# A factorization machine's sum over 50,000 features: eight rows a partition in one transfer, x as the stationary operand

## The chip, the cores and the metric

One core of a Trainium2 chip runs the kernel. The metric is the time of one execution on the device, in microseconds (us); less is better.

## The reference

```python
xf = x.astype(V.dtype)                 # x: 1024 x 50000 int32, here 0 or 1
xv = xf @ V                            # V: 50000 x 64 float32
sum_sq = jnp.sum(xv * xv, axis=-1)
sq_sum = xf @ jnp.sum(V * V, axis=-1)
second_order = 0.5 * (sum_sq - sq_sum)
linear = g_bias + xf @ bias            # bias: 50000 x 1
y = linear + second_order[:, None]     # 1024 x 1
```

x is 204.8 MB and is read once; V with its bias is 13 MB. Everything else is small.

## The kernel before

The sum over the 50,000 features (the contraction) is cut into 391 tiles of 128 features, which lie on the partitions. The host hands over x transposed (`x_t`, features by batch) and V with the bias as a 65th column. Two tiles make a chunk of x, 128 x 2048 int32 (1 MB, rows of 8192 bytes), four chunks a group of eight tiles, which has one load of V (`v_main`, 128 x 520 float32, rows of 2080 bytes). A loop body is two groups, so 8 chunks and 2 V loads; there are 24 bodies, and a tail of 7 tiles, in which the batch is taken in two halves of 512 (8 small chunks, the last of each half with 80 rows only).

Five queues work side by side and wait for each other by semaphores.

- SP issues every transfer. In the loop (L159 to L168) it waits until DVE has split the V group that a buffer held (L164), loads the next (L157), then waits for ACT to have converted a chunk (L167) and loads the next into its buffer (L154). Eight x buffers and two V buffers are in flight.
- ACT converts each chunk from int32 to bf16 (L225), after its landing, and after PE and DVE are done with the chunk that the bf16 buffer held before.
- DVE splits each V group (L271 to L297). V is written as the sum of three bf16 parts (high, mid, low), so that products with a whole number held exactly in bf16 keep float32's precision; the column c = bias - 0.5 * sum of V squared is split in the same way. All of it goes to `w_bf`, eleven instructions a group. DVE also takes a running maximum over the bits of every converted chunk (`check`, L311), from which the kernel learns at the end whether an x is 256 or more, so not exact in bf16.
- PE multiplies (L424): V's parts are the stationary operand, loaded as weights (128 columns of high and mid, 128 columns of low and c), x is the moving one, 512 batch columns at a time. Each tile has four matmuls, and four PSUM banks hold the sums: `acc_hm` and `acc_lc` for two halves of the batch, features of V on the partitions.

At the end (tail) ACT copies mid (L235) and c (L239) out of PSUM, DVE adds low, mid and high and squares (L361 to L365), PE sums the 64 squares and three c parts over the partitions by eight small matmuls for a half (`weigh`, L430), and ACT adds the global bias (L251). SP stores the 1024 results. DVE reduces the running maximum (L376), PE counts the flagged rows (L465), DVE copies the count (L381), and each engine loads it into a register (L468 on PE, for one) and branches (L192, L255, L385, L469): where the count is over zero, a second, exact float32 computation ("wide path") follows. With these inputs it never runs, and every engine jumps over its code. On PE that code is two unrolled bodies, the tail and the weighing.

The order of the work is the order in which each engine's program is written; there is no planner.

```python
sp.wait_ge(w_ready, (body - 1) * BODY_GROUPS + s + 1)
load_v(v_landed, body, s)
...
sp.wait_ge(x_converted, (body - 1) * BODY_CHUNKS + k + 1)
load_x(x_landed, body, k)
```

Of the kernel before, what the change touches and what calls it, by code (L numbers as in the profile page):

```python
# [6 lines left out]
ACT = mybir.ActivationFunctionType  # L7
# [11 lines left out]
BANK = 512  # L19
HALVES = BATCH // BANK  # L20
COLS = BATCH // P

GROUP = 8
CHUNK = 2
PER_GROUP = GROUP // CHUNK
BODY_GROUPS = 2
BODY_CHUNKS = BODY_GROUPS * PER_GROUP
TILES = -(-VOCAB // P)
BODIES = TILES // (GROUP * BODY_GROUPS)
GROUPS = BODIES * BODY_GROUPS  # L30
CHUNKS = GROUPS * PER_GROUP
TAIL = TILES - GROUPS * GROUP
TAIL_ROW = GROUPS * GROUP * P
LAST_ROWS = VOCAB - (TILES - 1) * P
# [3 lines left out]
FULL = TAIL - 1  # L38
PAIRS = [(t, min(2, FULL - t), P) for t in range(0, FULL, 2)]
TAIL_CHUNKS = [(h, *piece) for h in range(HALVES) for piece in (*PAIRS, (FULL, 1, LAST_ROWS))]  # L40
ALL_CHUNKS = CHUNKS + len(TAIL_CHUNKS)
FIRST_HALF_CHUNKS = ALL_CHUNKS - len(TAIL_CHUNKS) // HALVES
HALF_0_AFTER = FIRST_HALF_CHUNKS
HALF_CHUNKS = [FIRST_HALF_CHUNKS, ALL_CHUNKS]
assert HALVES == 2 and 1 < TAIL <= GROUP and CHUNK * BATCH >= 2 * BANK

WCOLS = 2 * P
C_AT = 3 * F
NPARTS = 3
PREP_STEPS = 10  # L50

# [5 lines left out]
def fm_kernel(nc, x_t, v_main, v_tail, g_bias, out):  # L57

    x_main = x_t[0:TAIL_ROW, :].rearrange("(c p j) b -> c p (j b)", p=P, j=CHUNK)
    x_full = x_t[TAIL_ROW:TAIL_ROW + FULL * P, :].rearrange("(t p) b -> p t b", p=P)
    x_last = x_t[TAIL_ROW + FULL * P:VOCAB, :]

    with ExitStack() as ctx:
# [6 lines left out]
        x_int = [sb(f"x_int{s}", [P, CHUNK * BATCH], I32) for s in range(BODY_CHUNKS)]  # L76
        x_bf = [sb(f"x_bf{s}", [P, CHUNK * BATCH], BF16) for s in range(BODY_CHUNKS)]
        v_raw = [sb(f"v_raw{s}", [P, GROUP * VB], F32) for s in range(BODY_GROUPS)]
        w_bf = [sb(f"w_bf{s}", [P, GROUP, WCOLS], BF16) for s in range(BODY_GROUPS)]
        v_raw_tail = sb("v_raw_tail", [P, TAIL * VB], F32)  # L80
        w_bf_tail = sb("w_bf_tail", [P, TAIL, WCOLS], BF16)
        v_sq = sb("v_sq", [P, GROUP, F], F32)
        v_rest = sb("v_rest", [P, GROUP, F], F32)
        v_sum = sb("v_sum", [P, GROUP], F32)
        c_full = sb("c_full", [P, GROUP], F32)
        c_rest = sb("c_rest", [P, GROUP], F32)
        top_bits = sb("top_bits", [P, CHUNK * BATCH], U16)
# [445 lines left out]
```

## Time and profile before

| | |
|---|---|
| time, median of 3 runs | 539.0 us (538.78, 539.0, 539.49) |
| profiled execution, span from first to last instruction | 537.0 us |
| time of that execution beyond its span | not recorded; the runs' median is 2.0 us above the span |
| bytes read from HBM | 217.8 MB |
| mean granted TensorE clock | 0.99 of full speed |

The profile lists for each engine how long it was busy, what ended each wait, and for the DMA engines what they moved. A share of busy time is a mean over the whole span. Where transfers are queued one behind the other, their pace is best seen in the engine that starts work at each landing, here ACT. Matmuls are pipelined: two that begin one behind the other overlap, so their pace is the time from start to start. PEld is PE's loading of the stationary operand, which can run beside a matmul.

### The profile page before, as it was taken

The numbers are of one execution on the slowest core, as the hardware profiler recorded it, in microseconds if no ns is written. First come the engines' busy times: TensorE is split into PE (matmuls) and PEld (weight loads), VectorE is DVE, ScalarE is ACT, GpSimd is POOL, SyncE is SP. The second block draws the span as 40 slices with busy tenths as digits, with TensorE's granted clock in tenths as the row PEclk, the third lists the DMA queues.
The fourth block names the chain that finished last, engine by engine and source line by source line (L and its number), as shares of the span: only waits on it lengthen the run. The fifth ranks groups of instructions, "written<-read, shape, count | busy, mean of one in ns | idle before, by whom it ended". The sixth has DMA issues, their size and how long they took to land.

```text
span 537.0 us, 6748 instructions
## 1 busy us (share of the span) xinstructions
PE 373.8 (70%) x1556; PEld 140.2 (26%) x1581; DVE 441.0 (82%) x756; ACT 375.5 (70%) x206; POOL 0.2 (0%) x4
## 2 busy tenths in 40 slices
PE   3766777677767777776777677767777776777683
PEld 1322222222222222222222222222222222222232
DVE  6699878887888788878878887888788878888885
ACT  5766776777677767777776777677767777777783
POOL 0000000000000000000000000000000000000000
PEclk9998999999999999999999999999999999999997
DMA  8999999999999999999999999999999999999990
GB/s 345 408 425 419 417 423 420 420 419 420 421 420 418 420 421 421 418 421 420 419 421 421 420 418 421 421 421 419 420 421 421 419 421 420 420 419 421 420 348 5
DMA packets 36822, 217.90 MB, mean 406 GB/s; under 512 B 4272, under 2 KB 4400, under 8 KB 12240
## 3 DMA queue, kind: packets, MB, share of 16 engines
q1 hardware_dynamic: 36816, 217.83, 98.5%
q8 instruction: 2, 0.03, 0.0%
q14 instruction: 4, 0.03, 0.0%
HBM read 217.81 MB, written 0.00 MB: 406 GB/s over the span
## 4 chain that ended last, share of the span: by engine, by line
DMA 87%; ACT 9%; issue 1%; SPq 1%; DVE 1%; PE 0%; ACTq 0%; DVEq 0%
DMA x_int<-x_t 87%; ACT x_bf L225 9%; SPq L154 1%; DVE top_of_row L376 0%; SPq L157 0%; PE acc_hm L448 0%; ACTq L223 0%; DVE xv L363 0%; DVE low_sb L361 0%; PE acc_lc L449 0%; ACT mid_sb L235 0%; DVE top_bits L311 0%; ACTq L224 0%; PE count_ps L465 0%; DVE row_wide L378 0%
## 5 line engine op out<-in xcount | busy, mean ns | idle before, releaser
L225 ACT CAST x_bf<-x_int 128x2048 bf16<-128x2048 int32 (+1 forms) x200 | 371.7, 1860 | 151.7 <-DMA x_int<-x_t 150.9
L424 PE MATMUL acc_hm<-x_bf,w_bf 128*128 128x512 bf16 x767 | 231.9, 384 | 153.6 <-ACT x_bf L225 139.7
L311 DVE TENSOR_TENSOR top_bits<-top_bits,x_bf 128x2048 uint16<-128x2048 uint16 (+1 forms) x200 | 240.2, 1201 | 16.2 <-ACT x_bf L225 0.9
L424 PE MATMUL acc_lc<-x_bf,w_bf 128*128 128x512 bf16 x745 | 224.6, 381 | 0.1
L424 PEld LDWEIGHTS acc_hm<-x_bf,w_bf 128*128 128x128 bf16 x768 | 60.2, 98 | 290.7 <-ACT x_bf L225 228.5
L424 PEld LDWEIGHTS acc_lc<-x_bf,w_bf 128*128 128x128 bf16 x768 | 75.5, 98 | 92.0 <-issue 2.2
L277 DVE CAST w_bf<-v_raw 128x512 bf16<-128x512 f32 x48 | 20.5, 427 | 66.7 <-DMA v_raw<-v_main 66.7
L289 DVE TENSOR_TENSOR w_bf<-v_rest,w_bf 128x512 bf16<-128x512 f32 x48 | 33.2, 693 | 0.0
L282 DVE TENSOR_REDUCE v_sum<-v_sq 128x8 f32<-128x512 f32 (+1 forms) x49 | 33.2, 677 | 0.0
L278 DVE TENSOR_TENSOR v_sq<-v_raw 128x512 f32<-128x512 f32 x48 | 32.9, 685 | 0.0
L280 DVE TENSOR_TENSOR v_rest<-v_raw,w_bf 128x512 f32<-128x512 f32 x48 | 32.9, 685 | 0.0
L284 DVE CAST w_bf<-v_rest 128x512 bf16<-128x512 f32 x48 | 20.0, 417 | 0.0
L297 DVE TENSOR_TENSOR w_bf<-c_rest,w_bf 128x8 bf16<-128x8 f32 x48 | 9.4, 196 | 1.6
L295 DVE CAST w_bf<-c_rest 128x8 bf16<-128x8 f32 x48 | 9.0, 188 | 1.6
L293 DVE TENSOR_TENSOR c_rest<-c_full,w_bf 128x8 f32<-128x8 f32 x48 | 8.3, 173 | 1.7
L291 DVE CAST w_bf<-c_full 128x8 bf16<-128x8 f32 x48 | 8.6, 180 | 0.0
L286 DVE SCALAR_TENSOR_TENSOR c_full<-v_sum,v_raw 128x8 f32<-128x8 f32 x48 | 8.0, 167 | 0.0
L448 PE MATMUL acc_hm<-x_bf,w_bf_tail 128*128 128x512 bf16 (+1 forms) x14 | 5.4, 382 | 1.5 <-ACT x_bf L225 1.5
L449 PE MATMUL acc_lc<-x_bf,w_bf_tail 128*128 128x512 bf16 (+1 forms) x13 | 4.9, 379 | 0.0
L430 PE MATMUL y_ps<-term_weights,terms 67*128 67x1 f32 x16 | 2.0, 244 | 2.2 <-DVE terms L365 2.2
L326 DVE MEMSET w_bf<- 128x1024 uint32 x2 | 1.8, 912 | 1.2 <-PEq L527 1.0
L430 PEld LDWEIGHTS y_ps<-term_weights,terms 67*128 67x128 f32 x16 | 2.0, 191 | 2.4 <-issue 2.4
(34 smaller groups left out, 19.2 us busy)
## 6 DMA issues: line engine op xcount, KB each, us to landing
x_int<-x_t SPq DMA_DIRECT2D x192, 1024.0 KB, 19.0
v_raw<-v_main SPq DMA_DIRECT2D x48, 260.0 KB, 16.9
x_int<-x_t SPq DMA_DIRECT2D x6, 512.0 KB, 13.8
x_int<-x_t SPq DMA_DIRECT2D x2, 160.0 KB, 10.8
v_raw_tail<-v_tail SPq DMA_DIRECT2D x1, 227.5 KB, 19.2
g_sb<-g_bias SPq DMA_DIRECT2D x1, 0.5 KB, 19.6
out<-y_sb SPq DMA_DIRECT2D x1, 4.0 KB, 1.4
```

The source lines that it names most:

```text
L225: nc.scalar.copy(x_bf[k][0:rows, 0:width], x_int[k][0:rows, 0:width]).then_inc(x_converted, 1)
L277: nc.vector.tensor_copy(hi, v[:, :, 0:F]).then_inc(step, 1)
L278: nc.vector.tensor_tensor(sq, v[:, :, 0:F], v[:, :, 0:F], ALU.mult).then_inc(step, 1)
L280: nc.vector.tensor_tensor(rest, v[:, :, 0:F], hi, ALU.subtract).then_inc(step, 1)
L282: nc.vector.reduce_sum(v_sum[:, 0:n], sq, AX_X).then_inc(step, 1)
L284: nc.vector.tensor_copy(mid, rest).then_inc(step, 1)
L289: nc.vector.tensor_tensor(lo, rest, mid, ALU.subtract).then_inc(step, 1)
L291: nc.vector.tensor_copy(c_hi, c_full[:, 0:n]).then_inc(step, 1)
L295: nc.vector.tensor_copy(c_mid, c_rest[:, 0:n]).then_inc(step, 1)
L297: nc.vector.tensor_tensor(c_lo, c_rest[:, 0:n], c_mid, ALU.subtract).then_inc(ready, 1)
L311: nc.vector.tensor_tensor(top, top, x_bf[k][0:rows, 0:width].bitcast(U16), ALU.max).then_inc(x_checked, 1)
L424: mm = nc.tensor.matmul(acc[h][:, :], cols, x_bf[k][:, at:at + BANK], start=start, stop=False)
```

## The change

- **Transfers.** V's rows are put behind the x rows by the host. A chunk is now eight features of each of 128 partitions with their V: one transfer of 128 x 8712 words (rows of 34,848 bytes, 4.46 MB). There are 45 chunks and three buffers (`slots`). SP reloads a buffer after the chunk's four pairs are converted and its V is split. Before the first chunk come the 80 features left over (`left`, rows of 4356 bytes); after the first three chunks comes the V of all that follows the main chunks (`v_late`, rows of 7800 bytes). Behind the main chunks come 11 pieces of two features a partition (1 MB, rows of 8192 bytes), then the last eight features a partition as 8 transfers of 128 batch columns each (rows of 4096 bytes).
- **PE.** x is the stationary operand: for each tile and each block of 128 batch columns one weight load of 128 x 128 and one matmul that streams 195 columns of V's parts (three parts of 64 columns and c). The sums of the eight blocks lie in eight PSUM banks, batch on the partitions.
- **DVE.** c is written into V's 65th column before the split, so the split has seven instructions, each waiting for the one before. The split of a chunk precedes its four checks; after the third chunk DVE splits the late V (four groups).
- **Tail.** Blocks end one by one: DVE adds a block's three parts from PSUM (`gather`) and forms the half squared sum with c in one instruction (`sum_squares`); the weighing matmuls and ACT's copies go. For the last block ACT converts one half and DVE the other. DVE adds the global bias.
- **Wide path.** One loop over pairs of tiles in place of unrolled bodies.

The diff, cut to its core (the wide path's code left out):

```diff
+CHUNKS = (ROWS - TAIL - 1) // (J * SLOTS) * SLOTS          # 45
+PIECES = (ROWS - TAIL - CHUNKS * J) // PAIR                # 11
...
+        slots = [sb(f"x_int{s}", [P, CW], I32) for s in range(SLOTS)]
+        x_bf = sb("x_bf", [P, RING * BW], BF16)
+        w_bf = [sb(f"w_bf{s}", [P, J, NPARTS, VPAD], BF16) for s in range(SLOTS)]
...
-            load_body(0, True)
-            sp.dma_start(v_raw_tail[:, :], v_tail[:, :]).then_inc(v_tail_landed, 16)
+            def load_chunk(body, s):
+                sp.dma_start(slots[s][:, :], xv_main[body * SLOTS + s, :, :]).then_inc(x_landed[s], 16)
+
+            sp.dma_start(left[0:LEFT, :], xv_left[:, :]).then_inc(left_landed, 16)
+            for s in range(SLOTS):
+                load_chunk(0, s)
+            sp.dma_start(v_late_sb[:, :], v_late[:, :]).then_inc(late_landed, 16)
             sp.dma_start(g_sb[:, :], g_bias[:, :]).then_inc(g_landed, 16)
             with sp.Fori(1, BODIES) as body:
-                load_body(body, False)
+                for s in range(SLOTS):
+                    sp.wait_ge(x_converted, ((body - 1) * SLOTS + s + 1) * PAIRS)
+                    sp.wait_ge(w_ready, (body - 1) * SLOTS + s + 1)
+                    load_chunk(body, s)
+            for i in range(PIECES):
+                if i % PIECES_A_SLOT == 0:
+                    used = CHUNKS - SLOTS + i // PIECES_A_SLOT + 1
+                    sp.wait_ge(x_converted, used * PAIRS)
+                    sp.wait_ge(w_ready, used)
+                sp.dma_start(piece_int(i), x_pieces[i, :, :]).then_inc(piece_landed[i], 16)
+            sp.wait_ge(x_converted, MAIN_PAIRS + PIECES_A_SLOT)
+            for q in range(BLOCKS):
+                sp.dma_start(tail_int(q), x_tail[q, :, :]).then_inc(tail_landed[q], 16)
...
+            def convert(body, s, k, first):
+                if k == 0:
+                    act.wait_ge(x_landed[s], (body + 1) * 16)
+                if not first:
+                    act.wait_ge(pair_summed, (body - 1) * RING + s * PAIRS + k + 1)
+                    act.wait_ge(x_checked, (body - 1) * RING + s * PAIRS + k + 2)
+                nc.scalar.copy(pair_bf(s * PAIRS + k), slots[s][:, k * BW:(k + 1) * BW]).then_inc(x_converted, 1)
...
+                hi, mid, lo = (w[:, :, q, 0:VB] for q in range(NPARTS))
+                nc.vector.tensor_tensor(sq, v[:, :, 0:F], v[:, :, 0:F], ALU.mult).then_inc(step, 1)
+                dve.wait_ge(step, base + 1)
+                nc.vector.reduce_sum(total, sq, AX_X).then_inc(step, 1)
+                dve.wait_ge(step, base + 2)
+                nc.vector.scalar_tensor_tensor(v[:, :, F], total, -0.5, v[:, :, F],
+                                               ALU.mult, ALU.add).then_inc(step, 1)
+                dve.wait_ge(step, base + 3)
+                nc.vector.tensor_copy(hi, v).then_inc(step, 1)
+                dve.wait_ge(step, base + 4)
+                nc.vector.tensor_tensor(rest, v, hi, ALU.subtract).then_inc(step, 1)
+                dve.wait_ge(step, base + 5)
+                nc.vector.tensor_copy(mid, rest).then_inc(step, 1)
+                dve.wait_ge(step, base + 6)
+                nc.vector.tensor_tensor(lo, rest, mid, ALU.subtract).then_inc(ready, 1)
...
+            def chunk_steps(body, s, first):
+                g = body * SLOTS + s
+                dve.wait_ge(x_landed[s], (body + 1) * 16)
+                if not first:
+                    dve.wait_ge(pair_summed, ((body - 1) * SLOTS + s + 1) * PAIRS)
+                split(chunk_v(s), w_bf[s], J, P, prep_step, g * PREP_STEPS, w_ready)
+                for k in range(PAIRS):
+                    check(g * PAIRS + k + 1, g * PAIRS + k + 1, pair_bf(s * PAIRS + k))
...
+            for i in range(PIECES):
+                check(MAIN_PAIRS + i + 1, MAIN_PAIRS + i + 1, pair_bf(i))
+            dve.wait_ge(x_checked, MAIN_PAIRS + PIECES + 1)
+            nc.vector.tensor_reduce(row_tops[:, 0:1], top_bits[:, :], AX_X, ALU.max).then_inc(tops_folded, 1)
...
+            def gather(q):
+                dve.wait_ge(block_summed, q + 1)
+                parts = acc[q][:, 0:SW].rearrange("p (n f) -> p f n", f=VB)
+                nc.vector.tensor_reduce(xv[:, q, :], parts, AX_X, ALU.add).then_inc(xv_ready, 1)
+
+            def sum_squares(q, ready, count, summed):
+                dve.wait_ge(ready, count)
+                row = xv[:, q, 0:F]
+                nc.vector.tensor_tensor_reduce(xv_sq[:, :], row, row, 0.5, xv[:, q, F:VB], ALU.mult, ALU.add,
+                                               y_raw[:, q:q + 1]).then_inc(summed, 1)
+
+            for q in range(BLOCKS - 1):
+                check_tail(q)
+                gather(q)
+                sum_squares(q, xv_ready, q + 1, y_summed)
+            dve.wait_ge(tail_checked, BLOCKS - 1)
+            nc.vector.tensor_reduce(row_tops[:, 1:2], tail_top[:, :], AX_X, ALU.max).then_inc(tops_folded, 1)
+
+            final, rest = tail_bf(BLOCKS - 1), slice(TW // 2, TW)
+            dve.wait_ge(tail_landed[BLOCKS - 1], 16)
+            nc.vector.tensor_copy(final[:, rest], tail_int(BLOCKS - 1)[:, rest]).then_inc(half_converted, 1)
+            dve.wait_ge(half_converted, 1)
+            dve.wait_ge(tail_converted, BLOCKS)
+            nc.vector.tensor_reduce(row_tops[:, 2:3], final.bitcast(U16), AX_X, ALU.max).then_inc(tops_folded, 1)
+            gather(BLOCKS - 1)
+            sum_squares(BLOCKS - 1, xv_ready, BLOCKS, y_summed)
...
+            def multiply_row(x, stride, w, start=False, stop=False):
+                for q in range(BLOCKS):
+                    mm = nc.tensor.matmul(acc[q][:, 0:SW], x[:, q * stride:q * stride + P], w[:, :, 0:VB],
+                                          start=start, stop=stop)
                 return mm
...
+            with pe.Fori(0, BODIES) as body:
+                for s in range(SLOTS):
+                    pe.wait_ge(w_ready, body * SLOTS + s + 1)
+                    for k in range(PAIRS):
+                        pe.wait_ge(x_converted, body * RING + s * PAIRS + k + 1)
+                        for j in range(PAIR):
+                            x = pair_bf(s * PAIRS + k)[:, j * BATCH:(j + 1) * BATCH]
+                            mm = multiply_row(x, P, w_bf[s][:, k * PAIR + j])
+                        mm.then_inc(pair_summed, 1)
```

## Rows read from the trace of the kernel before

**Rows 1.** Page, parts 1 and 2: engines over the span, GB/s by slice.

```profile
PE 373.8 (70%) x1556; PEld 140.2 (26%) x1581; DVE 441.0 (82%) x756; ACT 375.5 (70%) x206; POOL 0.2 (0%) x4
...
GB/s 345 408 425 419 417 423 420 420 419 420 421 420 418 420 421 421 418 421 420 419 421 421 420 418 421 421 421 419 420 421 421 419 421 420 420 419 421 420 348 5
```

**Rows 2.** Page, part 4: chain that ended last.

```profile
DMA 87%; ACT 9%; issue 1%; SPq 1%; DVE 1%; PE 0%; ACTq 0%; DVEq 0%
```

**Rows 3.** ACT timeline, mid kernel: start us, us, what [idle before <-releaser].

```profile
252.84 1.90 ACT L225 CAST x_bf<-x_int 128x2048 bf16<-128x2048 int32 x1 [1.25 <-DMA x_int<-x_t]
...
263.48 1.90 ACT L225 CAST x_bf<-x_int 128x2048 bf16<-128x2048 int32 x1 [1.39 <-DMA x_int<-x_t]
...
270.94 1.90 ACT L225 CAST x_bf<-x_int 128x2048 bf16<-128x2048 int32 x1 [0.59 <-DMA x_int<-x_t]
274.08 1.90 ACT L225 CAST x_bf<-x_int 128x2048 bf16<-128x2048 int32 x1 [1.24 <-DMA x_int<-x_t]
```

**Rows 4.** Timeline of all engines at the start (SPq issues DMAs).

```profile
0.74 0.41 SPq L157 DMA_DIRECT2D v_raw<-v_main  x1
...
6.20 1.90 ACT L225 CAST x_bf<-x_int 128x2048 bf16<-128x2048 int32 x1 [4.18 <-DMA x_int<-x_t]
...
29.10 1.90 ACT L225 CAST x_bf<-x_int 128x2048 bf16<-128x2048 int32 x1 [2.85 <-DMA x_int<-x_t]
```

**Rows 5.** Groups by shape: xcount | busy us, mean ns | idle.

```profile
L278 DVE TENSOR_TENSOR v_sq<-v_raw 128x512 f32<-128x512 f32 x48 | 32.9, 685 | 0.0
...
L277 DVE CAST w_bf<-v_raw 128x512 bf16<-128x512 f32 x48 | 20.5, 427 | 66.7 <-DMA v_raw<-v_main 66.7
...
L286 DVE SCALAR_TENSOR_TENSOR c_full<-v_sum,v_raw 128x8 f32<-128x8 f32 x48 | 8.0, 167 | 0.0
...
L311 DVE TENSOR_TENSOR top_bits<-top_bits,x_bf 128x1024 uint16<-128x1024 uint16 x6 | 4.1, 689 | 1.2 <-ACT x_bf L225 0.9
...
L376 DVE TENSOR_REDUCE top_of_row<-top_bits 128x1 f32<-128x1024 uint16 x1 | 1.2, 1220 | 0.0
...
L284 DVE CAST w_bf_tail<-v_rest 128x448 bf16<-128x448 f32 x1 | 0.6, 607 | 0.0
```

**Rows 6.** DVE timeline, mid kernel, four checks.

```profile
254.35 5.21 DVE L311 TENSOR_TENSOR top_bits<-top_bits,x_bf 128x2048 uint16<-128x2048 uint16 x4
```

**Rows 7.** Timeline of PE and its weight loads (PEld).

```profile
38.51 0.11 PEld L424 LDWEIGHTS acc_hm<-x_bf,w_bf 128*128 128x128 bf16 x2 [1.08 <-ACT x_bf L225]
...
39.17 0.31 PEld L424 LDWEIGHTS acc_hm<-x_bf,w_bf 128*128 128x128 bf16 x2
39.38 0.59 PE L424 MATMUL acc_hm<-x_bf,w_bf 128*128 128x512 bf16 x2
...
39.81 0.59 PE L424 MATMUL acc_lc<-x_bf,w_bf 128*128 128x512 bf16 x2
...
43.58 1.03 PE L424 MATMUL acc_hm<-x_bf,w_bf 128*128 128x512 bf16 x2 [3.17 <-DVE w_bf L297]
...
529.91 1.02 PE L430 MATMUL y_ps<-term_weights,terms 67*128 67x1 f32 x8 [2.20 <-DVE terms L365]
```

**Rows 8.** Stretches: busy by engine, granted clock, DMA share, GB/s.

```profile
43.00:46.50 3.50, 2.71 (x6) 1.04 (x8) 3.23 (x5) 2.90 (x2) 0.00 (x0) 0.51 1.02 418
```

**Rows 9.** Chain that ended last, its end.

```profile
514.57 9.76 DMA x_int<-x_t
...
531.80 0.15 DVE wide_count L381
```

**Rows 10.** Lines 469, 385, 69: ns min/median/max, first and last start.

```profile
L469 PEldq COMPARE_BRANCH  x1: 3757/3757/3757, 532.9 to 532.9; - x1
...
L385 DVEq COMPARE_BRANCH  x1: 63/63/63, 532.9 to 532.9; - x1
...
L69 SPq DRAIN  x1: 13/13/13, 533.4 to 533.4; - x1
...
L69 PEldq DRAIN  x1: 73/73/73, 536.7 to 536.7; - x1
```

More of the change, by code:

```diff
@@ L18, with fm_kernel @@
 VB = F + 1
-BANK = 512
[L20 to L50, printed above, removed]
+ROWS = VOCAB // P
+LEFT = VOCAB - ROWS * P
+J = 8
+PAIR = 2
+TAIL = 8
+SLOTS = 3
+CHUNKS = (ROWS - TAIL - 1) // (J * SLOTS) * SLOTS
+PIECES = (ROWS - TAIL - CHUNKS * J) // PAIR
+assert CHUNKS * J + PIECES * PAIR + TAIL == ROWS and CHUNKS % SLOTS == 0 and LEFT > 0
+PAIRS = J // PAIR
+BODIES = CHUNKS // SLOTS
+RING = SLOTS * PAIRS
+MAIN_PAIRS = CHUNKS * PAIRS
+PIECES_A_SLOT = 4
+LATE = PIECES * PAIR + TAIL
+WIDE_PAIRS = ROWS // PAIR
+assert PIECES < RING and PIECES <= PIECES_A_SLOT * SLOTS
+XW = J * BATCH
+CW = J * (BATCH + VB)
+BW = PAIR * BATCH
+VW = PAIR * VB
+BLOCKS = BATCH // P
+TW = TAIL * P
+assert BLOCKS * TW <= CW and 2 * TW == BW
+LATE_GROUPS = [(at, min(J, LATE - at)) for at in range(0, LATE, J)]
+NPARTS = 3
+VPAD = VB + 1
+SW = NPARTS * VB
+BANK = 512
+PREP_STEPS = 6
+TOPS = 3
 BF16_256 = 0x4380
[L57 to L67, printed above, removed]
+def fm_kernel(nc, xv_main, xv_left, x_pieces, x_tail, v_late, g_bias, out):
     with ExitStack() as ctx:
@@ L313, in body_steps @@
-            def body_steps(body, first=False, last=False):
-                for s in range(BODY_GROUPS):
-                    g = body * BODY_GROUPS + s + 1
-                    nxt = (s + 1) % BODY_GROUPS
-                    landed = (body + 1 + (s + 1) // BODY_GROUPS) * 16
-                    for q in range(PER_GROUP):
-                        k = s * PER_GROUP + q
-                        check(body * BODY_CHUNKS + k, k)
-                        if q == 0 and not (last and s == BODY_GROUPS - 1):
-                            split_group(g, nxt, landed, not first or s + 1 >= BODY_GROUPS)
@@ L427, in weigh @@
-            def weigh(h, rows):
-                for q in range(h * COLS // HALVES, (h + 1) * COLS // HALVES):
-                    mm = nc.tensor.matmul(y_ps[:, q:q + 1], terms[0:rows, q * P:(q + 1) * P], term_weights[0:rows, :],
-                                          start=True, stop=True)
-                return mm
-            def body_products(body, first):
-                for k in range(BODY_CHUNKS):
-                    s = k // PER_GROUP
-                    if k % PER_GROUP == 0:
-                        pe.wait_ge(w_ready, body * BODY_GROUPS + s + 1)
-                    multiply(body * BODY_CHUNKS + k, k, s, k % PER_GROUP * CHUNK, first and k == 0)
@@ L481, in wide_products @@
-                def wide_products(body, first):
-                    for k in range(BODY_CHUNKS):
-                        s = k // PER_GROUP
-                        if k % PER_GROUP == 0:
-                            pe.wait_ge(wide_v_ready, body * BODY_GROUPS + s + 1)
-                        multiply_wide(body * BODY_CHUNKS + k, k, s, k % PER_GROUP * CHUNK, first and k == 0)
-                wide_products(0, True)
-                with pe.Fori(1, BODIES) as body:
-                    wide_products(body, False)
@@ new lines, in _ @@
+                pe.wait_ge(wide_v_ready, 1)
+                multiply_wide(left[0:LEFT, :], left_v(), start=True).then_inc(wide_pair_summed, 1)
+                with pe.Fori(0, WIDE_PAIRS) as m:
+                    pe.wait_ge(wide_x_converted, m + 1)
+                    pe.wait_ge(wide_v_ready, m + 2)
+                    for j in range(PAIR):
+                        mm = multiply_wide(slots[0][:, j * BATCH:(j + 1) * BATCH], v_wide[:, j * VB:(j + 1) * VB])
+                    mm.then_inc(wide_pair_summed, 1)
```

480 lines of the change are left out of this document (195 added, 285 removed).

## The prediction, made before the changed kernel was run

> **What bounds the kernel now.** First the page. Its busy shares [rows 1] put no engine at its limit: DVE 82%, PE and ACT 70%. The transfers stand at 417 to 425 GB/s in nearly every slice, and the chain of work that ended last [rows 2] is 87% DMA. So I read the DMA's own pace next, in the timeline of ACT, whose conversions start when x lands [rows 3]. A body of 8 x chunks and 2 V groups takes 274.08 - 252.84 = 21.24 us; three x chunks without V between them take 270.94 - 263.48 = 7.46, 2.487 each. The start is in [rows 4], DVE's prices in [rows 5, 6], PE's in [rows 7, 8], and the end, which no transfer covers, in [rows 9, 10]. The last x lands at 514.57 + 9.76 = 524.33; the span ends at 537.0, so 12.6 us of compute and closing lie behind it. The time is thus start + transfers + end, if no engine falls behind.
>
> The three runs' median, 539.0, is 2.0 above the span of the profiled execution. I add that 2.0 to every span I work out. Under 0.2% (1.1 us) a measurement of this kernel can't tell from no change.
>
> **The transfers.** V's groups cost (21.24 - 8 x 2.487)/2 = 0.672 each. Each of 16 engines carries 8 of a DMA's 128 rows: 310.9 ns for a row of 8192 B, 84.0 ns for one of 2080 B. A line through both gives 0.03712 ns a byte (431 GB/s over 16 engines) plus 6.8 ns a row. The new row of 34,848 B then costs 1300 ns, and a chunk 10.40 us; its bytes now take 21.24/2 = 10.62. Bounds: without the line, at the x rows' own 421.6 GB/s, 10.58 (+8 us over 45 chunks); and 0.01 either way in the 7.46, its last digit, moves the line's chunk between 10.32 (-4) and 10.47 (+3). I take 10.40, as the two rows of before already differ in pace as length says.
>
> A rule of the Trainium skill (SBUF — State Buffer, "The DMA setup-cost knee") gives every transfer a fixed 2 us or so; by it, going from about 250 DMAs to 68 would be worth over 360 us. The trace does not agree: chunks of 1 MB land 2.487 us apart with many queued. The sum goes without it.
>
> 45 chunks 468.1; the left rows (80 x 4356 B, 5 an engine) 0.8; late V (128 x 7800 B) 2.4; 11 pieces of 2.487, 27.4; 8 tail blocks (128 x 4096 B) at 1.27, 10.2. Start: the first x landed at 6.20, behind 0.672 + 2.487, so the flow counts from 3.04 [rows 4]. The next body's first x came at 29.10 where 6.20 + 21.24 + 0.60 (tail V) = 28.04; the 1.06 lost beside the four-byte g rows I keep, as g is loaded at the same place. The last piece lands at 3.04 + 0.8 + 468.1 + 2.4 + 1.06 + 27.4 = 502.8, the last tail block at 513.0, against 524.33 now.
>
> **Does each engine keep up with 10.40 us a chunk?** ACT: 4 conversions of 1.90 [rows 3], 7.6. SP issues 68 DMAs for 250; slot n is reissued once chunk n is converted and split, about 8 us after landing, with two chunks (20.8 us) still queued.
>
> DVE: the split is now 7 instructions for 11. Square, reduction (as many elements) and the two subtractions at 0.69, two casts at 0.427, the sum update under 0.2: 3.8, and 0.3 for seven waits in a row, 4.1. Were the casts at the pace of the 448-wide one (0.607 for fewer elements), 0.5 more [rows 5]. Four checks 5.2 [rows 6]. Sum 9.3, at most 9.8: under 10.40, but close. Once, after the third chunk, DVE also splits four late groups, 16.3 us. Chunk 3's split then ends 9.3 + 16.3 + 4.1 = 29.7 us after chunk 2 landed; the queue runs dry at 10.40 + 3.4 + 20.8 = 34.6, less the 2.3 us from first issue to flow [rows 4]. 2.6 us are over; cost nothing, with the slow casts about nothing.
>
> PE: 3128 matmuls of 195 columns, each behind a load of x. Start to start, two 512-column matmuls take 0.43 (39.38 to 39.81), so 195 columns stream in 0.082; the loads lie inside that stream, and two loads alone began and ended within 0.11 [rows 7]. Floor 0.082; the nearest stream of load and tiny matmul, the last eight, runs at 1.02/8 = 0.128; I take 0.10. A chunk's 64 cost 6.4. PE now waits for the whole chunk's split and idles some 4 us each time. After an idle 3.17 the granted clock was 0.51 (1.2 of 2.4 GHz) for about 3.5 us [rows 7, 8]; so perhaps 21 matmuls of each chunk cost 0.164, +1.4, hidden with 2.6 us left. Nobody waits for PE but buffers used three chunks earlier. The serial case is a rival below.
>
> **The end.** DVE sets it, from the last piece at 502.8. Conversion 1.9; check 1.3; then the row maximum over 2048: 1024 took 1.22 [rows 5], so about 2.3. Seven blocks follow, each check 0.69, the sum of three parts from PSUM about 0.35 and the squared sum about 0.22 (195 and 64 elements; bounds 0.167, the 8-element instruction, and 0.685 for 512), waits 0.14: 1.40 each, 9.8. Blocks land every 1.27, so DVE falls behind them. Then maximum 1.25, the half block's cast 0.47, maximum 1.25, sum and squares 0.65, bias and flag 0.4, PE's count 0.25, the copy 0.2. Together 19.8. Now the copy ends at 531.95 and SP drains at 533.4 [rows 9, 10], 1.45 on.
>
> There PE is late alone: its branch over the wide path took 3.757 where DVE's took 0.063, and it drained at 536.7, 3.3 behind the others [rows 10]. Before, PE's wide path is two unrolled bodies, a tail and a weighing, 64 + 14 + 8 = 86 matmuls with their loads; as a loop it is 24. I take the stall as gone (bounds: 0 and 3.3). Final barrier 0.3. End: 502.8 + 19.8 + 1.45 + 0.3 = 524.4, and **526.4** as a time. The old end work (copy of mid, three passes, weighing) goes, but the new one starts 10 us ahead of the last landing and lags 11 behind it: of 12.6 gained, 11.3 is transfers, 3.3 the branch, and 2 given back.
>
> The Trainium skill's page Runtime: NRT & Kernel Launch, "Instruction fetch mechanics", says a taken branch whose target isn't in the fetched window waits for a fetch. The trace agrees at 3.757. The same rule could hit PE's longer loop (some 400 instructions a turn): 14 waits of that length would lie in PE's spare time.
>
> **Rivals.**
> Longer rows bring nothing: 10.58 a chunk, 8 us more, **534.4**. For it: the x rows' 421.6 may already be the ceiling, as only two lengths were seen. Against: the short rows are slower by just a fixed price. Chance 0.18.
>
> PE's branch still stalls: **529.7**. For: its jump is still there. Against: it is short now, and DVE jumps its short path in 0.063. Chance 0.10.
>
> PE becomes the bound: loads don't hide behind a stream of only 0.082. The point is 10.40/64 = 0.163 a pair; serial, 0.082 + 0.11 = 0.19, 3120 pairs take 593 us from about 18 (first chunk and its split) on, with the close some **618**, slower. For: a load per matmul was hidden so far under 0.215. Against: [rows 7], two loads in 0.11, and 0.128 at the end. Chance 0.08. The Trainium skill's TensorE: Matmul & The Clock Gate (Part 3, "The mechanism") says that weight loads overlap running matmuls only where the row groups differ, and here every load takes all rows, as before; the trace's 0.215 pace, with loads inside it, does not agree.
>
> **How the numbers follow.** The forecast has 0.52; its own range is 522 to 531 (row pace -4 to +3, end -1 to +2). The remaining 0.12 is split between a chunk at 10.25 (-7) or a shorter end, down to 519 (0.06), and DVE past 10.40 a chunk or a starved queue, eating the gain (0.03) or more than it (0.03). Range 520 to 536: it holds the forecast and both first rivals. Faster by over 0.2%: 0.52 + 0.18 + 0.10 + 0.06 = 0.86; slower 0.08 + 0.03 = 0.11; same 0.03.
>
> **What would show it.** The first conversion of a chunk every 10.4 us and about 428 GB/s per slice; DVE near 9.3 busy per 10.4; PE with a pause at each chunk; PE matmuls some 0.1 apart; DVE without a gap from the last piece to the flag; PE's last branch near 0.06. Wrong: a chunk at 10.6, PE without pauses, waits of SP on DVE's split, or 3.7 in the branch.

## The result, and the profile after

The changed kernel takes 521.9 us (four runs, 521.4 to 522.6) against 539.1 for the kernel before: a ratio of 0.968, with a 95% interval of 0.967 to 0.969. The forecast was 526.4 with a range of 520 to 536, so the time lies in the range, 4.5 us below the forecast. The profiled execution has a span of 520.4 us and took 522.2, 1.8 beyond its span.

The page of the kernel after, parts 1 and 2 (engines over the span; the span in 40 slices), answers to [rows 1].

```profile
PE 344.4 (66%) x3129; PEld 318.9 (61%) x3129; DVE 433.0 (83%) x583; ACT 358.6 (69%) x201; POOL 0.2 (0%) x4
...
PEclk9987578897897788878887887888788878878997
DMA  9999999999999999999999999999999999999990
GB/s 370 429 416 427 429 429 434 429 439 437 437 434 434 429 429 429 429 434 429 431 442 437 434 431 434 429 429 429 429 434 429 437 439 437 431 431 403 421 408 37
...
DMA packets 9750, 217.88 MB, mean 419 GB/s; under 512 B 1344, under 2 KB 1344, under 8 KB 2576
```

The busy shares tell little: DVE's is nearly that of before, PE's is a little lower although it runs twice as many matmuls. What differs is the line of GB/s: 429 to 442 in the middle where it was 417 to 425, for the same bytes. The granted clock, 0.99 on average before, is now 0.7 to 0.9 in most slices (a mean over stretches at its two levels, 1.2 and 2.4 GHz). It cost nothing, as PE still waits for DVE in every chunk.

The timeline of ACT shows the pace, as in [rows 3]: each of the rows for a main chunk (L230) begins when the chunk has landed.

```profile
14.62 7.30 ACT L230 CAST x_bf<-x_int 128x2048 bf16<-128x2048 int32 x4 [9.25 <-DMA x_int<-xv_main]
24.93 7.30 ACT L230 CAST x_bf<-x_int 128x2048 bf16<-128x2048 int32 x4 [3.02 <-DMA x_int<-xv_main]
36.60 7.30 ACT L230 CAST x_bf<-x_int 128x2048 bf16<-128x2048 int32 x4 [4.37 <-DMA x_int<-xv_main]
50.37 7.30 ACT L230 CAST x_bf<-x_int 128x2048 bf16<-128x2048 int32 x4 [6.46 <-DMA x_int<-xv_main]
...
473.37 7.30 ACT L230 CAST x_bf<-x_int 128x2048 bf16<-128x2048 int32 x4 [3.06 <-DMA x_int<-xv_main]
...
500.60 1.90 ACT L245 CAST x_bf<-x_int 128x2048 bf16<-128x2048 int32 x1 [0.60 <-DMA x_int<-x_pieces]
...
510.68 0.62 ACT L253 CAST x_bf<-x_int 128x512 bf16<-128x512 int32 x1 [0.16 <-DMA x_int<-x_tail]
```

From chunk 3 to chunk 44, (473.37 - 50.37)/41 = **10.317 us a chunk** (forecast 10.40). The start is less even: chunk 0 comes at 14.62, 0.4 later than 3.04 + 0.8 + 10.40; chunk 2 comes 11.67 after chunk 1, 1.35 late; chunk 3 comes 13.77 after chunk 2, that is 3.45 for the late V and g (forecast 2.4 + 1.06 = 3.46). The last piece lands at 500.60 (forecast 502.8), the last tail block at about 510.7 (513.0).

DVE's timeline for one chunk in mid kernel, with the split (L274 to L287) and the checks (L293), answers to [rows 5, 6].

```profile
256.64 0.69 DVE L274 TENSOR_TENSOR v_sq<-x_int 128x512 f32<-128x512 f32 x1 [1.17 <-DMA x_int<-xv_main]
...
259.97 0.70 DVE L287 TENSOR_TENSOR w_bf<-v_rest,w_bf 128x520 bf16<-128x520 f32 x1
260.58 5.21 DVE L293 TENSOR_TENSOR top_bits<-top_bits,x_bf 128x2048 uint16<-128x2048 uint16 x4
266.99 0.69 DVE L274 TENSOR_TENSOR v_sq<-x_int 128x512 f32<-128x512 f32 x1 [1.20 <-DMA x_int<-xv_main]
```

The split takes 260.58 - 256.64 = 3.94 us (forecast 4.1), the checks 5.21, and DVE then idles 1.2 us until the next chunk lands. So DVE keeps up with 10.32, by that 1.2.

PE's timeline of the same stretch and of the pieces:

```profile
250.47 7.26 PE L400 MATMUL acc<-w_bf,x_bf 128*128 128x195 bf16 x64 [3.01 <-DVE w_bf L287]
260.80 7.26 PE L400 MATMUL acc<-w_bf,x_bf 128*128 128x195 bf16 x64 [3.07 <-DVE w_bf L287]
...
485.79 11.09 PE L400 MATMUL acc<-w_late,x_bf 128*128 128x195 bf16 x128
```

Two stretches of PE's work on the chunk from 260.80, with the granted clock after the engines' busy times (columns: stretch, its length, then PE, PEld, DVE, ACT, POOL, clock, DMA share, GB/s):

```profile
260.80:264.30 3.50, 3.50 (x26) 3.26 (x27) 3.29 (x3) 3.12 (x2) 0.00 (x0) 0.60 0.99 428
264.30:268.10 3.80, 3.76 (x40) 3.47 (x38) 2.47 (x4) 1.09 (x1) 0.00 (x0) 0.92 0.98 422
```

A chunk's 64 pairs of load and matmul take 7.26 us here (5.63 to 8.48 over the kernel's chunks) and are followed by 3.07 of waiting for the next split. After that idle time the granted clock is 0.60 on average in the first 3.5 us (26 matmuls), so mostly at the lower level, then 0.92 (40 in 3.8). In the pieces, with no pause, 128 matmuls take 11.09, 0.087 each. By either price a chunk's 64 pairs stay under 10.32.

The end in DVE's timeline, from the last piece's check to the copy of the flag:

```profile
502.53 1.23 DVE L293 TENSOR_TENSOR top_bits<-top_bits,x_bf 128x2048 uint16<-128x2048 uint16 x1 [1.28 <-ACT x_bf L245]
503.79 2.29 DVE L325 TENSOR_REDUCE row_tops<-top_bits 128x1 f32<-128x2048 uint16 x1
505.99 0.68 DVE L331 TENSOR_TENSOR tail_top<-tail_top,x_bf 128x1024 uint16<-128x1024 uint16 x1
506.59 0.36 DVE L338 TENSOR_REDUCE xv<-acc 128x65 f32<-128x195 f32 x1
506.99 0.28 DVE L343 CUSTOM_DVE_ANT_0 xv_sq<-xv 128x64 f32<-128x64 f32 x1
507.19 0.08 DVE L343 DVE_READ_ACCUMULATOR2_ANT y_raw<- 128x1 f32 x1
507.19 0.69 DVE L331 TENSOR_TENSOR tail_top<-tail_top,x_bf 128x1024 uint16<-128x1024 uint16 x1
...
514.42 1.22 DVE L351 TENSOR_REDUCE row_tops<-tail_top 128x1 f32<-128x1024 uint16 x1
515.55 0.42 DVE L355 CAST x_bf<-x_int 128x512 bf16<-128x512 int32 x1
516.00 1.22 DVE L358 TENSOR_REDUCE row_tops<-x_bf 128x1 f32<-128x1024 uint16 x1
...
518.50 0.15 DVE L368 TENSOR_REDUCE wide_count<-acc 1x1 int32<-1x3 f32 x1 [0.26 <-PE acc L431]
```

From the last piece's landing to the copy of the flag DVE takes 518.65 - 500.60 = 18.05 us (forecast 19.8), without a gap but for the 0.26 in which PE counts. A tail block costs (514.42 - 505.99)/7 = 1.20 (forecast 1.40).

The branch over the wide path and the drains at the end (lines 435 and 61: ns min/median/max, first and last start), for [rows 10]:

```profile
L435 PEldq COMPARE_BRANCH  x1: 340/340/340, 519.6 to 519.6; - x1
...
L61 PEldq DRAIN  x1: 71/71/71, 520.0 to 520.0; - x1
...
L61 SPq DRAIN  x1: 13/13/13, 520.1 to 520.1; - x1
```

PE's branch takes 0.34 us for 3.757, and PE drains with SP, not 3.3 us behind it. The span ends 520.40 - 518.65 = 1.75 after the copy, as forecast (1.45 + 0.3).

So of the span's 537.0 - 520.4 = 16.6 us, 524.33 - 510.7 = 13.6 come from the last landing, 3.3 from PE's branch, and 0.3 went into DVE's end, which runs on for 8.0 us after the last landing where the copy came 7.6 after it before.

### The profile page after: what moved, and what is told of

Same layout as the page of the kernel before. It is cut to its first block, busy times and chain, and to the rows that moved or that the text cites. A ratio compares the mean times of both kernels' runs of the same rounds, so it can differ in the third digit from the quotient of the medians.

```text
span 520.4 us, 8587 instructions
## 1 busy us (share of the span) xinstructions
PE 344.4 (66%) x3129; PEld 318.9 (61%) x3129; DVE 433.0 (83%) x583; ACT 358.6 (69%) x201; POOL 0.2 (0%) x4
## 4 chain that ended last, share of the span: by engine, by line
DMA 67%; ACT 14%; DVE 11%; issue 6%; SPq 1%; ACTq 1%; DVEq 0%; PE 0%
DMA x_int<-xv_main 63%; ACT x_bf L230 13%; DMA x_int<-x_pieces 4%; DVE top_bits L293 3%; DVE v_rest L283 1%; DVE v_sum L276 1%; DVE v_sq L274 1%; DVE tail_top L331 1%; DVE row_tops L325 0%; DVE xv L338 0%; DVE w_bf L285 0%; DVE w_bf L281 0%; DVE w_late L287 0%; ACT x_bf L245 0%; SPq L168 0%
## 5 line engine op out<-in xcount | busy, mean ns | idle before, releaser
L230 ACT CAST x_bf<-x_int 128x2048 bf16<-128x2048 int32 x180 | 328.5, 1895 | 146.8 <-DMA x_int<-xv_main 146.8
L400 PE MATMUL acc<-w_bf,x_bf 128*128 128x195 bf16 x2880 | 320.2, 283 | 158.1 <-DVE w_bf L287 158.1
L400 PEld LDWEIGHTS acc<-w_bf,x_bf 128*128 128x128 bf16 x2880 | 297.7, 113 | 180.9 <-ACT x_bf L230 152.3
L293 DVE TENSOR_TENSOR top_bits<-top_bits,x_bf 128x2048 uint16<-128x2048 uint16 x191 | 233.7, 1224 | 21.8 <-ACT x_bf L245 7.6
L274 DVE TENSOR_TENSOR v_sq<-x_int 128x512 f32<-128x512 f32 x45 | 31.1, 691 | 49.9 <-DMA x_int<-xv_main 49.9
L276 DVE TENSOR_REDUCE v_sum<-v_sq 128x8 f32<-128x512 f32 (+2 forms) x50 | 33.7, 674 | 1.7
L287 DVE TENSOR_TENSOR w_bf<-v_rest,w_bf 128x520 bf16<-128x520 f32 x45 | 31.6, 703 | 1.6
L283 DVE TENSOR_TENSOR v_rest<-x_int,w_bf 128x520 f32<-128x520 f32 x45 | 31.5, 700 | 1.6
L245 ACT CAST x_bf<-x_int 128x2048 bf16<-128x2048 int32 x11 | 20.2, 1894 | 1.7 <-DMA x_int<-x_pieces 1.7
L400 PE MATMUL acc<-w_late,x_bf 128*128 128x195 bf16 x176 | 15.7, 248 | 2.6 <-ACT x_bf L245 2.6
L400 PEld LDWEIGHTS acc<-w_late,x_bf 128*128 128x128 bf16 x176 | 14.9, 97 | 3.3 <-ACT x_bf L245 3.3
L427 PE MATMUL acc<-w_late,x_bf 128*128 128x195 bf16 x64 | 7.1, 256 | 5.8 <-DVE x_bf L355 4.2
L427 PEld LDWEIGHTS acc<-w_late,x_bf 128*128 128x128 bf16 x64 | 5.3, 99 | 7.4 <-DVE x_bf L355 4.4
L287 DVE TENSOR_TENSOR w_late<-v_rest,w_late 128x520 bf16<-128x520 f32 (+1 forms) x4 | 2.7, 670 | 0.1
```

The source lines that it names most:

```text
L230: nc.scalar.copy(pair_bf(s * PAIRS + k), slots[s][:, k * BW:(k + 1) * BW]).then_inc(x_converted, 1)
L245: nc.scalar.copy(pair_bf(i), piece_int(i)).then_inc(x_converted, 1)
L274: nc.vector.tensor_tensor(sq, v[:, :, 0:F], v[:, :, 0:F], ALU.mult).then_inc(step, 1)
L276: nc.vector.reduce_sum(total, sq, AX_X).then_inc(step, 1)
L283: nc.vector.tensor_tensor(rest, v, hi, ALU.subtract).then_inc(step, 1)
L287: nc.vector.tensor_tensor(lo, rest, mid, ALU.subtract).then_inc(ready, 1)
```

## The experiments

The experiments ran on two chips, on which the kernel before takes 538.9 and 539.5 us (539.1 in the result). Half a us between kernels that ran on different chips therefore tells nothing.

**Is it the length of the rows?** `rows_cut` keeps everything, the 4.46 MB transfer too, but lays the data out so that each transfer's rows are a quarter as long, 512 of 8712 bytes:

```diff
-                sp.dma_start(slots[s][:, :], xv_main[body * SLOTS + s, :, :]).then_inc(x_landed[s], 16)
+                sp.dma_start(slots[s][:, :].rearrange("p (r f) -> p r f", r=4),
+                             xv_cut[body * SLOTS + s, :, :, :].rearrange("r p f -> p r f")).then_inc(x_landed[s], 16)
```

> The changed kernel with each chunk still one transfer, but its rows cut in four: 128 x 4 rows of 8712 bytes, each quarter a block of its own in memory. Theory (the pace goes by the length of a row): the two lengths seen in the changed kernel, 8192 B in 2.487/8 = 310.9 ns and 34,848 B in 10.317/8 = 1289.6 ns, give 0.0367 ns a byte and about 10 ns a row; 24 more rows for each engine cost 0.24 us a chunk, so chunks come every 10.56 us, the transfers get 11 us longer, and the time is about 533. Rival (the gain comes from fewer transfers, 45 in place of 240): the pace stays at 10.32 and the time at 522. Second rival (it comes from V's short rows being gone, whatever the length of the others): also 522.

Measured: 531.8 us (531.7 to 532.6), 0.986 of before (0.985 to 0.988). ACT's timeline of this kernel in mid kernel:

```profile
304.42 7.30 ACT L231 CAST x_bf<-x_int 128x2048 bf16<-128x2048 int32 x4 [3.33 <-DMA x_int<-xv_cut]
...
462.67 7.30 ACT L231 CAST x_bf<-x_int 128x2048 bf16<-128x2048 int32 x4 [3.34 <-DMA x_int<-xv_cut]
```

(462.67 - 304.42)/15 = 10.55 us a chunk. Nothing differs but the length of the rows and where they lie in memory, so 0.23 us of each chunk, 10 us in 45, hang on it. The transfers are 45 here too, and V's short rows are gone here too, so neither is what this kernel loses.

**Longer rows alone, in the kernel before.** `before_rows16k` gives the old kernel x chunks of 2 MB with rows of 16,384 bytes and half as many of them; V's transfers stay, and so does the compute, in conversions and checks of twice the width:

```diff
-CHUNK = 2
+CHUNK = 4
```

> The kernel before with one constant changed: four tiles in a chunk of x, so 2 MB with rows of 16,384 bytes, half as many x transfers, four buffers of twice the size; V's transfers as they were. Theory (row length): 32 rows fewer for each engine in a body, 0.32 us and a little for the completions, in 24 bodies 8 us: the body takes 20.9 us in place of 21.24, the time is about 531. By the 6.8 ns a row of the prediction it would be 5 us, 534. Rival (the gain is V's merging into the chunk, the pace of x rows stays): 539.

Measured: 535.1 us (534.8 to 536.1), 0.992 of before (0.990 to 0.994). Two of ACT's rows in this kernel's timeline, a body apart:

```profile
251.89 3.61 ACT L225 CAST x_bf<-x_int 128x4096 bf16<-128x4096 int32 x1 [1.95 <-DMA x_int<-x_t]
...
272.83 3.61 ACT L225 CAST x_bf<-x_int 128x4096 bf16<-128x4096 int32 x1 [1.93 <-DMA x_int<-x_t]
```

Two stretches of its tail (columns as above):

```profile
507.00:514.00 7.00, 5.86 (x28) 2.48 (x27) 4.49 (x3) 6.07 (x4) 0.00 (x0) 1.00 0.57 188
514.00:521.00 7.00, 5.29 (x24) 2.05 (x22) 6.04 (x9) 3.67 (x5) 0.00 (x0) 1.00 0.81 243
```

The pace is as expected, 272.83 - 251.89 = 20.94 a body for 21.24: over 24 bodies 7.2 us. The time fell by 3.8 only, so the total was a miss. The stretches show where: with four large buffers for eight small ones, the tail's transfers are issued late, and the DMA engines stand idle for 0.43 x 7 + 0.19 x 7 = 4.3 us. That leaves 2.9, and the spans of the two profiled executions differ by 537.0 - 534.3 = 2.7. Longer rows pay where something is still queued behind them; the change keeps three chunks and then 11 pieces queued, and its slices stay above 400 GB/s up to 507.4, three us before the last landing (137 GB/s in those three).

The runs put four row lengths beside each other. Through 8192 bytes (310.9 ns an engine, from [rows 3]) and 34,848 (10.317/8 = 1289.6 ns) runs a line of 0.0367 ns a byte plus 10 ns a row. It gives 330.0 for 8712 bytes, where `rows_cut` shows 10.55/32 = 329.7, and 611.7 for 16,384, where this kernel shows (20.94 - 2 x 0.672)/32 = 612.4. For V's 2080 bytes it gives 86.5, where 84.0 was derived: those short rows, on which the prediction's line leaned, are the ones that lie off it. In rows an engine for the same bytes, the kernel before has 40, `rows_cut` 32 and the changed kernel 8, at 10.62, 10.55 and 10.317 us. That V's rows lie off the line isn't the reading of a few rows: over 21 bodies of the same timeline a body takes 21.238 and x lands every 2.4862, which gives V (21.238 - 8 x 2.4862)/2 = 0.674, 84.3 ns.

**Is PE's branch a matter of the code that it jumps over?** `wide_long` writes five pairs of tiles into each turn of the wide path's loop, which never runs:

```diff
-                with pe.Fori(0, WIDE_PAIRS) as m:
...
+                with pe.Fori(0, WIDE_PAIRS // 5) as m:
+                    for u in range(5):
```

> The changed kernel with PE's wide path made long again: its loop body holds five pairs in place of one, 80 matmuls with their loads and 8 ahead of it; nothing of it is executed. Theory (the 3.757 us of PE's branch in the kernel before was the wait for code that lay far off): the branch takes 3 to 4 us in place of 0.34, PE drains some 3.3 us after the others, the time is about 525. Rival (the stall went for another reason, such as where the code happens to lie): 522, with the branch at 0.3.

Measured: 525.4 us (524.8 to 525.9), 3.5 above the changed kernel. Lines 435 and 61 of this kernel:

```profile
L435 PEldq COMPARE_BRANCH  x1: 3637/3637/3637, 519.7 to 519.7; - x1
...
L61 SPq DRAIN  x1: 13/13/13, 520.3 to 520.3; - x1
...
L61 PEldq DRAIN  x1: 72/72/72, 523.4 to 523.4; - x1
```

The stall is back at 3.64 us and PE drains 3.1 after SP, by nothing but instructions that no engine executes. While the branch lasts (519.7 to 523.4), the DMA queues that bring instructions move something in this kernel:

```profile
q8 instruction: 1, 0.02, 2.1%
```

(queue, kind, packets, MB, share of 16 engines). In the kernel before they do so during its 3.757 too; in the changed kernel's branch (519.6 to 520.0) they move nothing. The Trainium skill says in Runtime: NRT & Kernel Launch, "Instruction fetch mechanics", that a taken branch to a target outside the fetched window waits for a fetch. The three kernels agree with that, and 3.64 against 0.34 us is what it costs here.

**Does DVE set the end?** `fold` takes work from DVE's end alone: the running maximum's 2048 columns are folded to 1024 by one instruction of 0.69 in place of the reduction of 2.29, the tail's checks go on in the same columns, and one reduction at the end replaces two.

```diff
-            nc.vector.tensor_reduce(row_tops[:, 0:1], top_bits[:, :], AX_X, ALU.max).then_inc(tops_folded, 1)
+            nc.vector.tensor_tensor(top_bits[:, 0:TW], top_bits[:, 0:TW], top_bits[:, TW:BW], ALU.max).then_inc(tops_folded, 1)
+            dve.wait_ge(tops_folded, 1)
...
-            dve.wait_ge(tail_checked, BLOCKS - 1)
-            nc.vector.tensor_reduce(row_tops[:, 1:2], tail_top[:, :], AX_X, ALU.max).then_inc(tops_folded, 1)
...
-            nc.vector.tensor_reduce(row_tops[:, 2:3], final.bitcast(U16), AX_X, ALU.max).then_inc(tops_folded, 1)
+            check_tail(BLOCKS - 1)
+            dve.wait_ge(tail_checked, BLOCKS)
+            nc.vector.tensor_reduce(row_tops[:, :], top_bits[:, 0:TW], AX_X, ALU.max).then_inc(tops_folded, 1)
```

> The changed kernel with less work for DVE in the tail: the running maximum is folded from 2048 to 1024 columns by one maximum (0.69) in place of being reduced (2.29), the tail blocks' checks go on in the same buffer, and one reduction of 1.22 stands at the end in place of two; the last block gets a check of 0.69. Theory (DVE sets the end from the last piece on, without a gap): 2.29 + 1.22 + 1.22 - 0.69 - 0.69 - 1.22 = 2.1 us less, time about 519.8, the flag's copy ending 16 us after the last piece's landing in place of 18.1. Rival (the last block's landing, conversion and matmuls set the end): under 0.5 us less, and DVE idles before the last block.

Measured: 520.6 us (519.5 to 521.5). The last piece's conversion in this kernel's timeline of ACT:

```profile
500.46 1.90 ACT L244 CAST x_bf<-x_int 128x2048 bf16<-128x2048 int32 x1 [0.61 <-DMA x_int<-x_pieces]
```

The last row of its timeline of DVE:

```profile
516.47 0.15 DVE L366 TENSOR_REDUCE wide_count<-acc 1x1 int32<-1x1 f32 x1 [0.26 <-PE acc L429]
```

The copy of the flag ends 516.62 - 500.46 = 16.2 us after the last piece's landing, 1.9 sooner than 18.05 (expected 2.1), and the span is 518.3 for 520.4. The last tail block's conversion begins at 510.66, as in the changed kernel (510.68). So time taken from DVE alone is gained in the profiled execution, and DVE sets the end, not the landings. The runs' median falls by 1.3 only, on another chip, and the ratios to before overlap (0.963 to 0.968 against 0.967 to 0.969); the comparison on one chip follows below, in `fold_g`.

**What do g's four-byte rows cost?** In `g_in_late` the host appends g to the rows of the late V, and g's own transfer goes:

```diff
-            sp.dma_start(g_sb[:, :], g_bias[:, :]).then_inc(g_landed, 16)
...
+        "v_late": _np.concatenate([v_pieces, v_bias[b:c].reshape(P, TAIL * VB),
+                                   _np.full((P, 1), _np.asarray(L0_rec_g_bias), _np.float32)], axis=1),
```

> The global bias g is now the 1951st word of each row of the late V, so the transfer of 128 rows of four bytes is gone; nothing else differs from the changed kernel. Theory: those 128 rows hold the queue for the 1.09 us by which chunk 3 comes late (13.77 = 10.31 + 2.37 for the late V + 1.09). Then chunk 3's conversion begins 12.7 us after chunk 2's, every later landing is some 1 us earlier, and the time is 520.9. Rival: the 1.09 is a loss of the queue's start, or of the late V's own rows, and g rides along for nothing: chunk 3 still comes 13.8 after chunk 2, time 521.9.

Measured: 521.2 us (521.0 to 521.3), 0.966 of before (0.965 to 0.968). ACT's rows for chunks 2 and 3:

```profile
36.60 7.30 ACT L228 CAST x_bf<-x_int 128x2048 bf16<-128x2048 int32 x4 [4.41 <-DMA x_int<-xv_main]
49.44 7.30 ACT L228 CAST x_bf<-x_int 128x2048 bf16<-128x2048 int32 x4 [5.54 <-DMA x_int<-xv_main]
```

Chunk 3 comes 12.84 after chunk 2 instead of 13.77, as expected, and the median falls by 0.7, on another chip. But that the 128 rows, 512 bytes in all, hold the queue for 0.93 is not shown. `fold` has g's transfer as the changed kernel has it, and its chunks 2 and 3 stand 12.91 apart:

```profile
36.78 7.30 ACT L229 CAST x_bf<-x_int 128x2048 bf16<-128x2048 int32 x4 [4.37 <-DMA x_int<-xv_main]
49.69 7.30 ACT L229 CAST x_bf<-x_int 128x2048 bf16<-128x2048 int32 x4 [5.62 <-DMA x_int<-xv_main]
```

With g's transfer the distance is thus 12.91 here, 13.76 in `wide_long` and 14.68 in `pe_twice`; without it, 12.84 in both kernels (`g_in_late`, `fold_g`). What does show is the last piece: it lands at 499.7 and 499.9 without the transfer, between 500.5 and 500.8 with it (the changed kernel, `fold`, `wide_long`, `pe_half_more`). So leaving it out gained 0.6 to 1.1 us at the last piece in these executions; why its cost varies stays open.

The delay of chunk 2, 1.35 us here, stands in every kernel of this build (1.3 to 1.5). Between chunk 1 and chunk 2 of the changed kernel (24.93 to 36.60) the instruction queues move one transfer:

```profile
q8 instruction: 1, 0.02, 0.6%
```

Its share is 0.006 x 16 x 11.67 = 1.1 us of one DMA engine, and from 50.37 to 473, where the chunks come evenly, there is none. By these rows this transfer may be what delays the chunk; no run tests it.

**How far is PE from its limit?** `pe_half_more` and `pe_twice` give four, or all eight, of the blocks in a main chunk a second load and matmul into spare columns of the block's PSUM bank. What is summed in those banks is changed by it, so these kernels are read for their time alone.

```diff
                 for q in range(BLOCKS):
+                    if q < extra:
+                        nc.tensor.matmul(acc[q][:, 256:256 + SW], x[:, q * stride:q * stride + P], w[:, :, 0:VB],
+                                         start=True, stop=True, skip_group_check=True)
```

> In every main chunk four of the eight blocks get a second, identical load and matmul into columns that nobody reads: 96 pairs a chunk for 64. Theory (loads hide behind the streams, .087 us a pair at full clock, 64 pairs in 7.26 us with the pause's half clock in it): at most 7.26 + 32 x 0.087 = 10.04 us a chunk, under the transfers' 10.32, so PE stays hidden and the time is 522 to 523. Rival (PE is already near its limit, and a pair costs more once the pauses go): over 10.32 a chunk, 10.9 at 32 x 0.113, some +25 us, 547.

> As pe_half_more, with all eight blocks doubled: 128 pairs a chunk. Theory: 128 x 0.087 = 11.1 us of PE a chunk passes the transfers' 10.32, PE becomes the bound, has no pause and keeps the full clock; chunks come every 11.1, from the first split at 18.6 that gives 520 for the last chunk, 15 for the pieces and some 17 for the end: about 552. Rival (the pair price of .087 holds only in short stretches, and 7.26/64 = 0.113 is the price): 14.5 a chunk, about 705. If the time does not move at all, PE was never near a limit and the .163 a pair of the prediction's third rival was not the point at which it decides.

Measured: 523.3 us (522.1 to 523.9) with 96 pairs a chunk, 556.8 (556.0 to 557.0, 1.032 of before, 1.030 to 1.033) with 128. Two stretches of the first, each as long as a chunk's pace, 10.3 us:

```profile
247.00:257.30 10.30, 8.36 (x80) 7.82 (x78) 8.62 (x12) 7.28 (x5) 0.00 (x0) 0.83 1.00 433
257.30:267.60 10.30, 9.98 (x118) 9.75 (x116) 8.60 (x11) 7.20 (x5) 0.00 (x0) 1.00 1.00 430
```

The same stretch of the second:

```profile
257.30:267.60 10.30, 10.30 (x124) 10.30 (x122) 8.02 (x11) 7.43 (x4) 0.00 (x0) 1.00 1.00 433
```

With half as many pairs again, PE is busy for 8.36 to 9.98 of the 10.3 us and the transfers hardly notice: the time is 1.3 above the changed kernel's (expected 522 to 523). With twice as many it has no pause at all in mid kernel, and ACT there waits for it. Two conversions in its timeline, four apart:

```profile
280.29 1.90 ACT L230 CAST x_bf<-x_int 128x2048 bf16<-128x2048 int32 x1 [0.18 <-PE acc L403]
...
291.20 1.90 ACT L230 CAST x_bf<-x_int 128x2048 bf16<-128x2048 int32 x1 [0.77 <-PE acc L403]
```

A chunk now comes every 10.91 us, 10.91/128 = **0.085 us a pair** at the full granted clock, with a load of all rows in each. The expected time was 4.8 too low for a reason of its own: PE's row in the same timeline

```profile
64.93 0.34 PE L401 MATMUL acc<-w_bf,x_bf 128*128 128x195 bf16 x1 [11.73 <-DVE w_bf L287]
```

shows that PE waits 11.73 us for chunk 3's split, which stands behind the late V's split on DVE. The expectation had left that out; the pace, 10.91 for the 11.1 taken, gives back some 8 us over 42 chunks. In the changed kernel the same wait lies in PE's spare time.

**The two findings together.** `fold_g` has the edits of `fold` and of `g_in_late`.

> The folded row maximum (fold) and g inside the late V (g_in_late) together. Theory: the one shortens DVE's end, the other moves the last landing, so they add up: 520.63 less about 1, 519.6. Rival: once DVE's end is shorter than the spacing of the tail blocks, something else ends last and the sum is not had: 520.6.

Measured: **519.3 us** (519.2 to 519.5), 0.963 of before (0.961 to 0.964), and 2.6 below the changed kernel. On the same chip `g_in_late` stands 1.9 above it (521.0 to 521.3, with no overlap), which is what `fold` took from DVE's end: this is the comparison that shows DVE's end in the runs. The gain of `fold` stands in full beside g's move, and this is the fastest version here.

## Why the prediction was right, step by step

- **What bounds the kernel** held: start, transfers and end, with every engine under the transfers' pace. `pe_twice` shows the other case and `fold` shows who owns the end.
- **The row price.** The mechanism, a fixed price a row, held, and `rows_cut` shows it directly. The size was off: 6.8 ns a row, measured 10; so the chunk at 10.40 came to 10.317, at the lower bound of 10.32. That step took the price from V's 2080-byte rows, which come cheaper than the line through the long ones. It is worth 44 x 0.083 = 3.7 us; 1.35 of that went into chunk 2's delay, which no term foresaw, and 0.4 into a later chunk 0, so the landing was 502.8 - 500.6 = 2.2 early.
- **g's 1.06** held as a number, in part by luck: 3.45 for late V and g where 3.46 was taken. With g inside its rows the late V takes 12.84 - 10.32 = 2.52 for the 2.4 taken, which leaves 0.93 for g's transfer in this execution, and 0.07 in that of `fold`. The term took a loss beside the g rows as theirs without a test.
- **The end.** The term of 19.8 was mis-sized by 1.75. A tail block costs 1.20 where 1.40 was taken: its check of 0.69 occupies DVE for 0.60 only, as the next instruction begins before it has ended, and gather and sum with all their waits take 0.60 where 0.71 was taken. Seven blocks make 1.4 of the 1.75. That DVE falls behind blocks which land every 1.27 was wrong too: they land every (510.68 - 505.72)/4 = 1.24, and at 1.20 it gains on them a little, and its lag is the 2.29 and 1.23 ahead of the blocks. Closing, 1.75, held.
- **PE's branch** was taken as gone; it takes 0.34, not 0.06, and ends no later than SP, so the 3.3 are gained. `wide_long` brings them back. The waits that the prediction allowed for at the turns of PE's longer loop don't show: from 50.37 to 473 the instruction queues move nothing.
- **PE and DVE hidden** held. DVE: 9.15 of 10.32 (forecast 9.3). PE: 7.26 a chunk where 6.4 + 1.4 = 7.8 was taken, the clock falling in each pause as [rows 8] had it. The bounds for a pair were 0.082 and 0.128; it is 0.085 to 0.087, so the load hides nearly whole.
- **The queue past the late V** (2.6 us over) held as far as the profile shows: the slice of 65 to 78 us moves 429 GB/s.

The forecast lay 4.5 us too high because the row price and the end were both taken too dear; the delays of chunks 0 and 2, which no term held, hid 1.75 of it.

The sum: landing -2.2, end -1.75, closing 0, together the span's 520.4 - 524.4 = -4.0; of the other 0.5, 0.2 is that 1.8 us lie beside the profiled span and not 2.0, and 0.3 that the profiled execution (522.2) stands above the median (521.9).

The rivals: longer rows that bring nothing would have had 10.58 a chunk, and `rows_cut` at 10.55 is very nearly that kernel, 9.9 us slower. The branch that still stalls is `wide_long`. PE as the bound decides at 10.317/64 = 0.161 a pair; with the 96 pairs of `pe_half_more` that threshold is 10.317/96 = 0.107, with the 128 of `pe_twice` 0.081, and the pair's 0.085 lies between: the one is hidden, the other is the bound. The Trainium skill's page TensorE: Matmul & The Clock Gate (Part 3, "The mechanism") says in its list that a load overlaps a running matmul only across different row groups. These traces do not agree: a load of all rows with each matmul leaves 0.085 a pair. They fit what the same section says ahead of that list, that a load into the background weight buffer is pulled ahead too.

## What to carry to other kernels

Where transfers set the pace and the profile's slices look full, compare the time per row for two lengths: a fixed price a row shows there, and longer rows take it away without a byte less. Lay parameters that arrive with the data into the same rows, and keep enough queued through the tail, or the gain is given back there. Then look at the engine that runs last without a gap, and at any jump over code that never runs.

## What was not expected of the hardware

- One line holds from 8192 to 34,848 bytes a row within 0.2% (0.0367 ns a byte plus 10 ns a row), so 34,848-byte rows still gain over 16,384; rows of 2080 bytes are cheaper than the line, 84 ns for 86.5.
- A transfer of 128 rows of four bytes stands beside a loss that varies: chunk 3 comes 12.91, 13.76, 13.77 and 14.68 us after chunk 2 in four kernels that have it, 12.84 in the two that don't. The dear end is worth 1.8 us, some 800 KB at 430 GB/s; what makes it vary is not shown.
- A pair of a 128 x 128 load and 195 columns runs at 0.085 us throughout when PE has no pause (granted clock 1.00), and 0.113 on average when it pauses 3.07 us a chunk: twice the work in a chunk takes 10.91 us for 7.26, not twice as long.
- In `pe_half_more` the pauses shrink and the granted clock rises with that: 0.83 in one stretch of 10.3 us, 1.00 in the next, with a mean of 0.95 for 0.84.
